# The coordinate broadcasts of a gather: contraction over 128 partitions instead of 64

**Trace summary.** One profiled execution on the slowest core, in us unless ns is written; L12 is line 12 of the kernel. 1 busy time (PEld: TensorE's weight loads), 2 busy tenths in 40 slices (PEclk: granted clock), 3 DMA queues, 4 the chain that ended last, 5 costly groups with the idle time before them and its releaser, 6 DMA issues. The chain is left out here.

```text
span 6627.7 us, 82974 instructions
## 1 busy us (share of the span) xinstructions
PE 5551.3 (84%) x31744; PEld 2864.6 (43%) x31744; DVE 3648.0 (55%) x4509; ACT 2252.6 (34%) x3475; POOL 1438.0 (22%) x1828
## 2 busy tenths in 40 slices
PE   4878788769998999798997888888878868878876
PEld 2333343247776777676774222222222232223222
DVE  5888888856655665322232455544545545545544
ACT  2222222022221221000001676655666626634651
POOL 0222222300000000210110343333333333323330
PEclk7888888779998999899998798876888877878877
DMA  0000000010000000201113103011030051045002
GB/s 27 19 20 19 20 19 19 13 65 13 13 7 20 13 13 11 101 39 64 58 57 86 25 6 70 8 35 38 8 69 6 6 144 41 6 58 100 6 32 90
DMA packets 201945, 242.86 MB, mean 37 GB/s; under 512 B 142377, under 2 KB 143977, under 8 KB 200777
## 3 DMA queue, kind: packets, MB, share of 16 engines
q1 hardware_dynamic: 201544, 237.45, 13.3%
HBM read 136.75 MB, written 100.66 MB: 36 GB/s over the span
## 5 line engine op out<-in xcount | busy, mean ns | idle before, releaser
L1441 PE MATMUL ps<-g_coord,l_spread 64*128 64x512 f32 x3072 | 1214.5, 570 | 432.0 <-ACT g_kw L1383 249.6
L1416 DVE SCALAR_TENSOR_TENSOR g_prod<-g_vw,ps 128x1024 f32<-128x1024 f32 x768 | 918.2, 1217 | 772.7 <-PE ps L1467 772.7
L1397 POOL TENSOR_SCALAR g_kw<-g_kw 128x512 f32<-128x512 f32 x1536 | 920.6, 613 | 1639.7 <-ACT g_kw L1383 1626.7
L1383 ACT ACTIVATE g_vw<-ps,l_index 128x512 f32<-128x512 f32 x1536 | 1009.8, 683 | 531.9 <-PE ps L1441 530.0
L1441 PEld LDWEIGHTS ps<-g_coord,l_spread 64*128 64x128 f32 x3072 | 495.5, 221 | 1596.9 <-ACT g_vw L1383 664.7
L1383 ACT ACTIVATE g_kw<-ps,l_index 128x512 f32<-128x512 f32 x960 | 657.5, 686 | 1356.9 <-PE ps L1441 1352.7
L1290 PE MATMUL ps<-o_pad,o_ow 128*128 128x512 f32 x3456 | 850.9, 408 | 8.4 <-DVE o_pad L822 7.7
L1093 PE MATMUL ps<-l_pair,l_w 128*128 128x512 f32 x3072 | 779.3, 403 | 0.0
L1290 PEld LDWEIGHTS ps<-o_pad,o_ow 128*128 128x128 f32 x3456 | 656.7, 190 | 197.0 <-DVE o_pad L822 7.9
L1406 DVE TENSOR_SCALAR g_kw<-ps,l_index 128x512 f32<-128x512 f32 x576 | 430.5, 747 | 484.6 <-PE ps L1441 484.6
L1093 PEld LDWEIGHTS ps<-l_pair,l_w 128*128 128x128 f32 x3072 | 574.7, 191 | 156.2 <-issue 29.4
(11 more groups left out here) (247 smaller groups left out, 4716.1 us busy)
## 6 DMA issues: line engine op xcount, KB each, us to landing
g_coord<-coords SPq DMA_DIRECT2D x96, 512.0 KB, 6.9
coords<-o_parts SPq DMA_DIRECT2D x32, 1024.0 KB, 4.0
l_x<-xcur SPq DMA_DIRECT2D x16, 1024.0 KB, 6.2
coords<-o_parts SPq DMA_DIRECT2D x32, 512.0 KB, 5.1
g_img<-dense SPq DMA_DIRECT2D x96, 128.0 KB, 8.4
gathered<-g_res SPq DMA_DIRECT2D x48, 256.0 KB, 2.0
l_xn<-in_x SPq DMA_DIRECT2D x8, 1024.0 KB, 4.9
l_acc<-in_x SPq DMA_DIRECT2D x8, 1024.0 KB, 4.9
```

Source lines behind the costliest of these rows:

```text
L1383: nc.scalar.activation(to, bank(a % 2), ACT.Relu, bias=index[:, 0:1]).then_inc(sem("ring_read"), 1)
L1397: nc.gpsimd.tensor_scalar(part, part, 1.0, 0.0, ALU.min, ALU.max).then_inc(sem("clamped"), 1)
L1416: nc.vector.scalar_tensor_tensor(prod[:, n % PB, 2 * half:2 * half + 2, :].rearrange("p r n -> p (r n)"), vw[:, n % VB, 2 * half:2 * half ...
L1441: return nc.tensor.matmul(bank(to), spread[y:y + 64, h, c, :], coord[y:y + 64, s, t, j * HALF:(j + 1) * HALF], start=True, stop=True)
```

**Old kernel.**

- median of 3 runs: 6658.04 us (6641.09 to 6679.8)
- profiled execution: 6629.27 us, span 6627.7 us
- mean granted TensorE clock, whole span: 0.854 of full speed
- TensorE busy: 5551.3 us (84%)
- VectorE, ScalarE, GpSimd busy: 3648.0, 2252.6, 1438.0 us
- broadcasts (L1441), first to last start: 3612.4 to 6435.7 us, 3072 of them
- TensorE idle ahead of a broadcast, waiting for ScalarE: 432.0 us in all

**Computes.**

```python
py = jnp.clip(yy + off[:, :, 0], 0.0, H - 1)
px = jnp.clip(xx + off[:, :, 1], 0.0, W - 1)
...
v00, v01, v10, v11 = (g(y0, x0), g(y0, x1), g(y1, x0), g(y1, x1))
return v00 * (1 - wy) * (1 - wx) + v01 * (1 - wy) * wx + v10 * wy * (1 - wx) + v11 * wy * wx
```

**Patch.** Both parts of `spread` become 128 partitions tall, with zeros where the other kind's coordinates lie. Each broadcast multiplies all 128 partitions of `coord`. The constant and its staging copy double in size (128 x 1024 to 128 x 2048 values); order, banks, waits and the number of instructions stay.

```diff
-                        y = 64 * (kind == "v")
+                        y = int(kind == "v")
...
-                        return nc.tensor.matmul(bank(to), spread[y:y + 64, h, c, :],
-                                                coord[y:y + 64, s, t, j * HALF:(j + 1) * HALF], start=True, stop=True)
+                        return nc.tensor.matmul(bank(to), spread[:, y, h, c, :],
+                                                coord[:, s, t, j * HALF:(j + 1) * HALF], start=True, stop=True)
...
-        "spread": st.sb("spread", [P, 2, 4, P], F32R), "fold": st.sb("fold", [P, QUADS, BLK]),
+        "spread": st.sb("spread", [P, 2, 2, 4, P], F32R), "fold": st.sb("fold", [P, QUADS, BLK]),
...
-    spread = np.zeros((2, 2, UNITS, 2, 4, 2, 4, P), np.float32)
+    spread = np.zeros((2, 2, UNITS, 2, 4, 2, 2, 4, P), np.float32)
...
-                spread[0, :, q, h, n, h, n, q * SIDE:(q + 1) * SIDE] = 1
-                spread[1, :, n, h, q, h, n, q * SIDE:(q + 1) * SIDE] = 1
-    spread = spread.reshape(P, 2, 4, P)
+                spread[0, :, q, h, n, 0, h, n, q * SIDE:(q + 1) * SIDE] = 1
+                spread[1, :, n, h, q, 1, h, n, q * SIDE:(q + 1) * SIDE] = 1
+    spread = spread.reshape(P, 2, 2, 4, P)
```

More of the change, by code:

```diff
@@ L1550, in load_constants @@
     with ExitStack() as own:
-        spread_f = own.enter_context(nc.sbuf_tensor("spread_f", [P, 2, 4, P], F32))
+        spread_f = own.enter_context(nc.sbuf_tensor("spread_f", [P, 2, 2, 4, P], F32))
         ow_f = {n: own.enter_context(nc.sbuf_tensor(f"ow_f{n}", [P, 6, P], F32)) for n in (2, 3)}
@@ L1554, in load_constants @@
         loads = [
-            (spread_f[:, :, :, :], t["sel_spread"]), (cols[2][0:CM, :, 0], t["bn1"]), (cols[2][CM:P, :, 0], t["bn1"]),
+            (spread_f[:, :, :, :, :], t["sel_spread"]), (cols[2][0:CM, :, 0], t["bn1"]), (cols[2][CM:P, :, 0], t["bn1"]),
             (cols[3][0:CM, :, 0], t["bn2"]), (cols[3][CM:P, :, 0], t["bn2"]), (cols[4][:, :, :], t["bn3"]),
@@ L1585, in _ @@
                 dve.wait_ge(sem("loaded"), 16 * len(loads))
-                link(nc.vector.tensor_copy(c["spread"][:, :, :, :], spread_f[:, :, :, :]))
+                link(nc.vector.tensor_copy(c["spread"][:, :, :, :, :], spread_f[:, :, :, :, :]))
                 for n in (2, 3):
```

**After the run.** Change in run time: -4.2%.

The kernel takes 6374.36 us (median of 4 runs, 6371.35 to 6376.47) against 6649.57 us before in the same comparison (4 runs, 6627.7 to 6679.8): a ratio of 0.9583, interval 0.9543 to 0.9623, 275 us less. In the profiled executions the span falls from 6627.7 to 6373.3 us, and the fall lies between the first and the last broadcast: 3612.4 to 6435.7 us before is 2823 us, 3624.4 to 6179.2 us after is 2555 us.

What follows compares the result with a forecast made beforehand. In the gathers TensorE, ScalarE and VectorE pass banks to each other, none busy throughout, and TensorE's clock falls at times. 6658 - 173 (clock) + 15 (lost overlap) = 6500 us, 8 in 10 between 6300 and 6710.

Steps and rivals of the forecast that it cites:

- The forecast of a higher clock: In the gathers, whole-array broadcasts help hold the granted clock; 346 us if all low stretches go, half taken, 173 us less.
- low stretches: Parts of the gathers at 1.2 instead of 2.4 GHz, put at about 40% of the time; expected to shrink.
- Where the clock falls: In the gathers the clock was said to fall without any idle stretch, with TensorE in steady work at 4706.
- The lost overlap: Broadcasts of weights and row weights in the gathers can no longer overlap: at most 50 us more, likelier 15 us.
- its bound of 50 us: Most the lost overlap could cost in the gathers: 0.13 us at the low clock in each of 384 quads.
- The strongest way to the other side: In the gathers the clock stays and every quad pays the lost overlap: near 6708 us; slower overall had chance 0.25.

**Why the prediction was right, and where its terms were off.**

**The cause.** The time fell because TensorE's granted clock in the gathers rose from 0.80 to 0.98 of 2.4 GHz, and it rose because every broadcast now works 128 partitions of the array instead of 64. (The broadcasts are the matmuls that spread the coordinates, "k" for image rows and "v" for image columns; a quad, 16 channels by 512 positions, has eight.) Three kernels without overlapping broadcasts and with the same order of work show it: with 64 partitions in each broadcast the clock was 0.51 and the time 7580.91 us, with 72 it was 0.51 and 7583.03 us, with 96 it was 0.95 and 6440.5 us; the kernel after, with 128, has 0.98 and 6374.36 us. The row products, which multiply images by k weights, and the folds, which sum over columns, are the other two kinds of matmul in the gathers; they are not touched by the change and went from 743 and 746 ns on the mean to 607 and 605 ns. Why more partitions raise the clock, no run shows.

**It is not the busier TensorE.** One rival was that the clock rose because the broadcasts now follow one another and keep TensorE streaming. With 64 partitions and no overlap TensorE was busy for 1267.37 of 1360 us, 93%, at a clock of 0.51; after the change it was busy for 85% at 0.98. The Trainium skill, "TensorE: Matmul & The Clock Gate", section "What's actually happening", says that "the default state is throttled, and activity releases the throttle"; here the kernel that was busier had the lower clock, so that sentence does not tell the two apart, and the measured clock decides.

**It is not the undivided array either.** Another rival was that a broadcast must only stop taking one half of an array divided in two. A broadcast of 72 partitions no longer fits in a half, and its kernel took as long as the one with 64 (7583.03 and 7580.91 us).

**The forecast of a higher clock was right; its size was halved for no reason in the rows.** The prediction reasoned that broadcasts through the whole array would help to hold the clock, said that no row showed it yet, and had that right. It put the time without low stretches at 346 us less, (6.60 - 5.70) us in 384 quads, and took half, 173 us. Both steps were short. The 5.70 us of a quad at the full clock was the longer of two alternating quads; the two together took 10.93 us at the full clock, 5.47 us each. And nearly all of the low stretches went. At the full clock a quad takes 5.47 us before and 5.70 us after; over 1360 us of the first gather it takes 6.64 and 5.93 us. What lies above the full-clock time falls from 1.17 to 0.23 us, which in 384 quads is about 360 us. Not all of the 1.17 us was the clock's: in that stretch TensorE waited 36.2 us before and 36.6 us after for the DMA of the coordinates, 0.18 and 0.16 us a quad, so nearly all that the clock cost there is gone.

**Where the clock falls.** The prediction said that the clock fell without any idle stretch. Between the rows that it showed, TensorE waited 0.59 us (ahead of 4704.07) and 0.20 us (ahead of 4705.34) for ScalarE; it waited as long in the quad from 4201.05 to 4206.75, which ran at 1.00 throughout. So these waits alone do not tell where the clock falls, but the work was not without a gap.

**The lost overlap was taken for 15 us and costs about 90.** The prediction read the 0.66 us by which three broadcasts delayed the fold before, at the full clock, as three in series (3 x 512 columns at 2.4 GHz are 0.64 us) and concluded that hardly any overlap was there to lose. The starts in TensorE's timeline before show otherwise: a v and a k broadcast began together at 4202.12 and the third 0.34 us later. After the change the three start one after the other and delay the fold by 0.89 us. Two quads take 11.40 instead of 10.93 us, 0.235 us each, and 384 of these are 90 us; its bound of 50 us was passed. The error came from reckoning starts out of the column count: here the first broadcast after the row products held up the next for 0.34 us, not 0.21 us.

**The sum.** About 360 us of clock less 90 us of overlap is 270 us; 275 us were measured. The two errors had opposite signs, and the time forecast, 6500 us, was 126 us too long, within its range of 6300 to 6710 us.

**The strongest way to the other side** was that the clock stays where it is and the lost overlap is paid in each quad, 6708 us. Its price was too low. At the full clock the lost overlap costs 0.235 us a quad; at the low one, three broadcasts in series delayed the fold by 1.57 us (72 partitions each) where the prediction reckoned 1.28 us, against 1.15 us before, 0.42 us more. In 384 quads that is 90 to 161 us; an estimate from these figures, with the clock left where it was, is 6750 to 6820 us. No run has just this case. The nearest, with only the v broadcasts 128 partitions tall, lost the overlap, kept a clock of 0.77, and took 6901.25 us, 1.0451 of before (interval 1.0415 to 1.0487); part of that is broadcasts of 128 and 64 partitions in turn, which delayed the fold by 1.87 us at the low clock, not 1.57, and by 1.09 us at the full one, not 0.89.

**What to carry to other kernels.**

A matmul on part of the array can cost more than it saves: where the granted clock falls while TensorE is busy, try filling the array, even with rows of zeros, and look at the lengths of the matmuls that were not touched to see whether the clock came back. Do it for all of such matmuls at once: with only the v broadcasts 128 partitions tall the kernel took 4.5% longer than before, because the overlap went, matmuls of two heights in turn cost time of their own, and the clock did not come back (0.77). The Trainium skill, "TensorEngine Tiling (Array Packing)", section "When to Use Tiling", puts a contraction of 64 down for two row tiles; here, with little overlap to win (0.23 us a quad at the full clock), the measurement is against it.

**What the runs showed that I had not expected.**

- Putting both kinds on one half of the array took the clock down. In the kernel before, k and v broadcasts stood on the two halves of the array and could run together, and the clock of the gather was 0.80; putting both on the same half, with the size and number of matmuls unchanged, took it to 0.51 and the kernel from 6600.33 to 7580.91 us. Whether the overlap or the use of both halves held the clock was not tried apart.
- Heights in turn cost time. With v broadcasts of 128 and k of 64 partitions, three of them delayed the fold by 1.09 us at the full clock; with all of 128 it was 0.89 us.
- The step between 72 and 96 partitions is sharp, 0.51 to 0.95, while 64 and 72 show the same clock to two digits. Why is open: 80 and 88 were not tried.
- Where the gathers went between the two levels, the time varied more. The kernel before ranged over 96 us in eight runs of one comparison (6563.45 us at a mean granted clock of 0.866 to 6659.06 us at 0.848); the kernel whose gathers were almost always at the low level ranged over 4 us (7579.14 to 7583.14), and the kernel after over 5 us (6371.35 to 6376.47).
